# A six-stage transformer kernel: regrouped feed-forward, base products issued early, just-in-time self-attention projections

## The edit

- Feed-forward: the seven turns are grouped as (0), (1, 2), (3, 4), (5), (6) instead of (0, 1), (2, 3), (4, 5), (6). There are 40 row sums in place of 32, with the same matmuls in all. The load of the next turn's gate and up weights is issued ahead of the down weights of the present one, and the conversions of the weights are given units by tables.
- Self attention: only block 0 of the first pair is projected before the loop. The rest follows tables (`QK_AT`, `V_AT`, `ROWS_AT`). The evacuations of queries and values, and the split of the output weights, go to VectorE. The two batches of a pair alternate. There are 40 fillers fewer.
- Second cross attention: fewer fillers at the start, GpSimd's first splits in another order. At its end the last stage's base products of batches 0 to 3 stand between the last units, into banks kept over both stages, in place of 29 fillers.
- Last stage: the low-rank products first, five base banks, the last scale on ScalarE.
- First cross attention: the value weights are split in four pieces, five fillers fewer.

```diff
-                idle_products(pe, m, turn[:, 0:P], 9)
-                pe.wait_ge(s["v_lo"], 1)
+                idle_products(pe, m, turn[:, 0:P], 4)
...
-        qp, kvp, qt, kt, score, turn, mixed, rows = (pb(n) for n in ("qp", "kvp", "qt", "kt", "score", "turn", "mixed", "rows"))
+        qp, kvp, qt, score = m.late.bank
+        kt, turn, mixed, rows = (pb(n) for n in ("kt", "turn", "mixed", "rows"))
...
                     if t < 2:
                         roots(t)
-                        split_o(0, 2 * t)
-                        split_o(0, 2 * t + 1)
-                    if g <= G:
+                        split_o(0, t)
+                    if t == 2:
+                        split_o(0, 2)
+                        split_o(0, 3)
+                    if t == 3:
+                        split_kv(1, 0)
+                        split_kv(1, 1)
+                    if 4 <= t < B:
+                        split_q(1, b - 4)
+                        split_o(1, b - 4)
+                    if 1 < g <= G:
...
-                idle_products(pe, m, rows[:, 0:P], 5)
+                idle_products(pe, m, rows[:, 0:P], 2)
...
-                        idle_products(pe, m, rows[:, 0:P], 20)
+                        idle_products(pe, m, rows[:, 0:P], 0)
...
+                def base(b, read, n):
+                    pe.wait_ge(s["split_q"], PIECES_Q * G)
+                    pe.wait_ge(n4["lo"], b + 1)
+                    pe.wait_ge(s[read], n)
+                    for c in range(KC):
+                        three(pe, m.late.bank[b][:, :], m.xT_hi[:, c, b * P:(b + 1) * P], m.xT_lo[:, c, b * P:(b + 1) * P],
+                              q_hi[:, 0, c, :], q_lo[:, 0, c, :], c == 0, False)
+
                 scores(UNITS - 1)
+                base(0, "qn", UNITS)
                 out_rows(UNITS - 3)
...
-                idle_products(pe, m, qp[:, 0:P], 9)
+                pe.wait_ge(s["kn"], UNITS)
+                base(1, "v_lo", UNITS)
...
-                idle_products(pe, m, qp[:, 0:P], 6)
+                base(2, "qT", UNITS)
                 out_rows(UNITS - 1)
                 turn_batch(UNITS - 2)
-                idle_products(pe, m, qp[:, 0:P], 14)
+                base(3, "masked", UNITS)
                 turn_batch(UNITS - 1)
...
-TABLE = [(hb, k) for hb in range(2 * math.ceil(TILES / GROUP)) for k in range(min(GROUP, TILES - GROUP * (hb // 2)))]
+GROUPS = ((0,), (1, 2), (3, 4), (5,), (6,))
+HALVES = 2 * len(GROUPS)
+TABLE = [(hb, k) for hb in range(HALVES) for k in range(MT * len(GROUPS[hb // 2]))]
...
-        mid = {n: [n - LAG] for n in range(LAG, 25)}
-        end = {}
-        mid[25], end[25], mid[26], end[26], mid[27], end[27] = [20, 21], [22], [23], [24], [25], [26, 27]
+        mid = {3: [0, 1], 4: [2, 3], 5: [4, 5], 6: [6, 7], **{n: [n - 1] for n in range(9, 22)}, 22: [22], 23: [24, 25], 24: [26, 27],
+               25: [28, 29], 26: [30, 31], 27: [32, 33]}
+        end = {21: [21], 22: [23], 27: [34, 35]}
+        LATE = 4 * (HALVES - 1)
...
+        weight_units = {1: (1, 1, 2, 2), 2: (3, 4, 4, 5), 3: (6, 7, 8, 9), 4: (10, 11, 12, 13), 5: (14, 15, 16, 17), 6: (18, 19, 20, 21)}
+        down_units = {0: (1, 1, 1, 2, 2, 2), 1: (3, 3, 4, 5, 5, 6), 2: (7, 7, 7, 8, 8, 8), 3: (10, 10, 11, 12, 12, 13),
+                      4: (14, 14, 15, 16, 16, 16), 5: (18, 18, 19, 20, 20, 21), 6: (22, 22, 23, 24, 24, 25)}
...
                 for T in range(TURNS):
+                    if T < TURNS - 1:
+                        if T >= 2:
+                            sp.wait_ge(s["w"], KC * (T - 1))
+                        elif T == 1:
+                            sp.wait_ge(s["w_first"], KC)
+                        ffn_stage_inputs(sp, io, *stage[(T + 1) % 2], T + 1, s["ld_even" if T % 2 else "ld_odd"])
                     if T:
-                        if T >= 3:
-                            sp.wait_ge(s["w"], KC * (T - 2))
-                        elif T == 2:
-                            sp.wait_ge(s["w_first"], KC)
-                        ffn_stage_inputs(sp, io, *stage[T % 2], T, s["ld_odd" if T % 2 else "ld_even"])
                         sp.wait_ge(s["dn_sub"], T)
...
-                idle_products(pe, m, ring[RING - 2][:, 0:P], 7)
+                idle_products(pe, m, ring[RING - 2][:, 0:P], 2)
...
+    QK_AT = {0: (0, 1), 2: (0, 2), 4: (0, 3), 5: (1, 0), 6: (1, 1), 9: (1, 2), 12: (1, 3), 13: (2, 0), 14: (2, 1), 17: (2, 2),
+             20: (2, 3), 21: (3, 0), 22: (3, 1), 23: (3, 2), 24: (3, 3)}
+    V_AT = {1: 0, 3: 1, 7: 2, 8: 3, 15: 4, 16: 5, 25: 6, 28: 7}
+    ROWS_AT = {10: 0, 11: 1, 18: 2, 19: 3, 26: 4, 27: 5, 31: 6, 35: 7}
+    LAST_PAIR = B // 2 - 1
+
+    def unit(u):
+
+        p, k = u // (2 * AC), u % (2 * AC)
+        i, c = (k // AC, k % AC) if p == LAST_PAIR else (k % 2, k // 2)
+        return 2 * p + i, c
...
-        def evac_q(act, p, c, src):
-            return act.activation(qT[:, p % 2, c, :], src, ACT.Identity, bias=bias[:, 0, c:c + 1])
-
-        def evac_v(act, b, src):
+        def evac_q(dve, p, c, src):
+            dve.tensor_scalar(qT[:, p % 2, c, :], src, bias[:, 0, c:c + 1], None, ALU.add).then_inc(s["q"], 1)
+
+        def evac_v(dve, b, src):
...
-            act.activation(blocks[:, :, 0:AD], heads[:, :, 0, :], ACT.Copy)
-            act.activation(blocks[:, :, 2 * ROW - AD:2 * ROW], heads[:, :, 1, :], ACT.Copy).then_inc(s["vt"], 1)
+            dve.tensor_copy(blocks[:, :, 0:AD], heads[:, :, 0, :])
+            dve.tensor_copy(blocks[:, :, 2 * ROW - AD:2 * ROW], heads[:, :, 1, :]).then_inc(s["vt"], 1)
...
-                for c in range(AC):
-                    pair_qk(pe, 0, c, score4[:, c, 0:PAIR], None, s["q_lo"] if c == 0 else None).then_inc(s["proj"], 1)
...
+                pair_qk(pe, 0, 0, score4[:, 0, 0:PAIR], None, s["q_lo"]).then_inc(s["proj"], 1)
+                pair_qk(pe, 0, 0, None, score4[:, 1, 0:PAIR], s["k_lo"]).then_inc(s["proj"], 1)
...
-                    if t == 3 or 25 <= t < STEPS - 5:
+                    if t in (29, 30, 32, 33, 34):
                         pe.wait_ge(s["prT"], min(t - 2, UNITS))
                         idle_products(pe, m, turn[:, 0:P], 5)
...
-                    if t == 1:
-                        idle_products(pe, m, pv[:, 0:P], 10)
...
-        BANKS = 4
+        EARLY = 4
...
-        rows = [pb(f"rows{i}") for i in range(BANKS)]
-        small, turned = pb("small"), pb("turned")
+        rows = [*m.late.bank, pb("rows4")]
...
-                base(0)
+                low_rank(0)
                 pe.wait_ge(s["q"], 1)
...
-                for b in range(1, B):
+                base(EARLY)
+                for b in range(EARLY):
+                    adapted(b)
+                for b in range(EARLY + 1, B):
+                    adapted(b - 1)
                     base(b)
-                    adapted(b - 1)
                 adapted(B - 1)
...
+                for b in range(B):
+                    act.wait_ge(s["shift"], b + 1)
+                    act.activation(m.xtok[:, b, :], m.xtok[:, b, :], ACT.Identity, bias=shift[:, b:b + 1],
+                                   scale=m.rstd[:, b:b + 1]).then_inc(n5["x"], 1)
```

More of the change, by code:

```diff
@@ L55, with __init__ @@
 class Late:
-    def __init__(self, sb):
+    def __init__(self, sb, pb):
+        self.bank = [pb(f"late_bank{i}") for i in range(4)]
         self.q_hi, self.q_lo = (sb("late_" + n, [P, 2, KC, D], F32R) for n in ("q_hi", "q_lo"))
@@ L992, in _ @@
             def _(dve):
-                dve.wait_ge(s["v_hi"], 1)
-                dve.tensor_tensor(v_lo, raw_v, raw(v_hi), ALU.subtract).then_inc(s["v_lo"], 1)
+                for c in range(KC):
+                    dve.wait_ge(s["v_hi"], c + 1)
+                    dve.tensor_tensor(v_lo[:, c, :], raw_v[:, c, :], raw(v_hi[:, c, :]), ALU.subtract).then_inc(s["v_lo"], 1)
                 for c in range(KC):
@@ L1175, in project_kv @@
                     cols = slice(b * P, (b + 1) * P)
-                    if g == 0:
-                        pe.wait_ge(s["kv0_lo"], 1)
-                    elif b == 0:
+                    if g and b == 0:
                         pe.wait_ge(s["split_kv"], PIECES_KV * g)
@@ L1183, in project_kv @@
                     for c in range(KC):
+                        if u == 0 and c % 2 == 0:
+                            pe.wait_ge(s["kv0_lo"], c // 2 + 1)
                         last = three(pe, kvp[:, 0:KW], m.cT_hi[:, c, cols], m.cT_lo[:, c, cols],
@@ L1296, in _ @@
             def _(act):
-                act.activation(kv_hi[:, 0, :, :], raw_kv[:, :, :], ACT.Copy).then_inc(s["kv0_hi"], 1)
+                for i in range(2):
+                    act.activation(kv_hi[:, 0, 2 * i:2 * i + 2, :], raw_kv[:, 2 * i:2 * i + 2, :], ACT.Copy).then_inc(s["kv0_hi"], 1)
                 for i in range(2):
@@ L1347, in _ @@
             def _(dve):
-                dve.wait_ge(s["kv0_hi"], 1)
```

(96 more changed lines are left out.)

201 lines of the change are left out of this document (93 added, 108 removed).

## The computation

```python
x = _layernorm(x + _L0_attn_ref(x, ...))        # state-space mixer
x = _layernorm(x + _L0_xattn_ref(x, ctx, ...))  # cross attention, 16 heads
x = _layernorm(x + _L0_ffn_ref(x, ...))         # silu(x @ gate) * (x @ up) @ down, int weights, inner width 1792
x = _layernorm(x + _L1_attn_ref(x, ...))        # causal self attention, 32 heads of 16, alibi
x = _layernorm(x + _L1_xattn_ref(x, ctx, ...))  # cross attention, 32 heads, rms-normed q and k
x = _layernorm(x + _L1_ffn_ref(x, ...))         # x @ W.T + b + low-rank product with a routed scale per batch
```

## Baseline

| | before |
|---|---|
| median of three executions | 1679.01 us (1676.1 to 1681.4) |
| the profiled execution's own time | 1680.96 us |
| its span, first to last instruction | 1679.2 us |
| granted TensorE clock, mean | 0.982 |
| PE (TensorE matmul) busy | 1575.3 us (94%) |
| VectorE (DVE) busy | 932.6 us (56%) |
| ScalarE (ACT) busy | 803.6 us (48%) |
| GpSimd (POOL) busy | 769.3 us (46%) |

### Its profile

One profiled execution on the slowest core, in us unless ns is written; L12 is line 12 of the kernel. 1 busy time (PEld: TensorE's weight loads), 2 busy tenths in 40 slices (PEclk: granted clock), 3 DMA queues, 4 the chain that ended last, 5 costly groups with the idle time before them and its releaser, 6 DMA issues. The chain is left out here.

```text
span 1679.2 us, 29888 instructions
## 1 busy us (share of the span) xinstructions
PE 1575.3 (94%) x11188; PEld 1316.2 (78%) x11188; DVE 932.6 (56%) x1647; ACT 803.6 (48%) x2447; POOL 769.3 (46%) x625
## 2 busy tenths in 40 slices
PE   6999999999997699998999879999999999999978
PEld 3777897888886488878777678888888888888866
DVE  3847503333365778775667734555555555555755
ACT  3342325444443355536999724454454454544520
POOL 3403214343421788842533545555555545554423
PEclk9999999999999799999999999999999999999999
DMA  6100200010102552203000031101101101100001
GB/s 207 38 1 1 57 20 20 20 41 2 52 2 82 182 175 98 79 1 120 1 2 26 29 113 38 39 26 38 46 19 51 38 27 39 32 26 14 1 1 51
DMA packets 62258, 77.85 MB, mean 46 GB/s; under 512 B 12136, under 2 KB 41316, under 8 KB 62116
## 3 DMA queue, kind: packets, MB, share of 16 engines
q1 hardware_dynamic: 61652, 74.63, 13.9%
q0 software_dynamic: 464, 1.32, 0.3%
HBM read 73.85 MB, written 2.10 MB: 45 GB/s over the span
## 5 line engine op out<-in xcount | busy, mean ns | idle before, releaser
L1145 POOL TENSOR_TENSOR xa_rs<-xa_ms,minus_half 128x5 f32<-128x5 f32 x64 | 74.7, 1168 | 170.0 <-DVE xa_ms L1395 169.9
L1151 POOL TENSOR_TENSOR xa_prob<-xa_prob,xa_inv 128x512 f32<-128x512 f32 x64 | 66.7, 1042 | 136.2 <-DVE xa_inv L1362 136.2
L763 POOL TENSOR_TENSOR xa_prob<-xa_prob,xa_inv 128x1024 f32<-128x1024 f32 x32 | 60.7, 1896 | 140.8 <-DVE xa_inv L1023 140.8
L1342 ACT ACTIVATE xa_prob<-xa_prob,xa_peak 128x128 f32<-128x128 f32 x256 | 99.7, 391 | 41.9 <-DVE xa_peak L1406 41.9
L1390 DVE TENSOR_REDUCE xa_ssq<-pre 128x4 f32<-128x512 f32 x64 | 43.9, 686 | 135.6 <-ACT pre L1328 135.6
L1699 DVE SCALAR_TENSOR_TENSOR ff_acc<-ff_ring,ff_sT,ff_acc 128x512 f32<-128x512 f32 x140 | 100.4, 747 | 21.6 <-ACT ff_acc L1653 12.7
L1599 PE MATMUL ff_ring<-xT_hi,ff_w 128*128 128x512 f32 x224 | 91.7, 410 | 18.1 <-DVE ff_acc L1699 13.5
L100 PE MATMUL xa_qp<-late_q_hi,xT_hi 128*128 128x512 f32 x256 | 107.2, 419 | 0.0
L1328 ACT ACTIVATE pre<-xa_qp 128x512 f32<-128x512 f32 x64 | 38.2, 597 | 142.6 <-PE xa_qp L102 142.6
L100 PE MATMUL xa_rows<-late_o_hi,xa_out_hi 128*128 128x512 f32 x256 | 102.6, 401 | 1.9 <-DVE xtok L1369 1.9
L2092 ACT ACTIVATE pre<-pre,sa_peak 128x128 f32<-128x128 f32 x256 | 99.2, 397 | 9.5 <-DVE sa_peak L2131 9.3
(11 more groups left out here) (415 smaller groups left out, 5054.6 us busy)
## 6 DMA issues: line engine op xcount, KB each, us to landing
pre<-in_wq SPq DMA_DIRECT2D x8, 1024.0 KB, 5.8
late_raw_o<-in_wo SPq DMA_DIRECT2D x8, 1024.0 KB, 5.2
ff_dn_q<-in_down_w SPq DMA_DIRECT2D x7, 512.0 KB, 3.8
ff_dn_z<-in_down_z SPq DMA_DIRECT2D x7, 512.0 KB, 4.9
ff_dn_s<-in_down_s SPq DMA_DIRECT2D x7, 512.0 KB, 6.1
pre<-in_wq SPq DMA_DIRECT2D x16, 192.0 KB, 3.5
pre<-in_wo SPq DMA_DIRECT2D x16, 192.0 KB, 3.9
pre<-in_xT SPq DMA_DIRECT2D x2, 1024.0 KB, 13.7
```

Source lines behind the costliest of these rows:

```text
L763: pool.tensor_tensor(prob[:, t % 3, :, :], prob[:, t % 3, :, :], bc(inv[:, t % 3, :], 2, [P, Q, KEYS]), ALU.mult).then_inc(s["norm"], 1)
L1145: pool.tensor_tensor(rs[:, :], ms[:, :], m.minus_half[:, 0:Q + 1], ALU.pow).then_inc(s["rs"], 1)
L1151: pool.tensor_tensor(prob[:, u % 2, :, :], prob[:, u % 2, :, :], bc(inv[:, u % 2, :], 2, [P, Q, S]), ALU.mult).then_inc(s["norm"], 1)
L1342: last = act.activation(prob[:, u % 2, h, :], prob[:, u % 2, h, :], ACT.Exp, bias=peak[:, u % 2, h:h + 1], accum_out=total[:, u % 2, h:h + 1])
```

## Expected

TensorE, 94% busy, was taken to set the time, so only its idle time and fillers could go. Terms of 11, 13, 6, 12 and 1 us sum to 43 us: 1636 us, 1620 to 1655 in 8 of 10 cases.

## Timing with the edit

The edit saved 1.6% of the run time.

The kernel takes 1650.17 us (1649.28 to 1652.54), against 1677.78 us for the kernel before in the same comparison: a ratio of 0.9835, 95% interval 0.9814 to 0.9855, 27.6 us less.

The account below looks back on a forecast made before the run.

Parts of the forecast that it names:

- Fillers as gain: Self attention and second cross attention: removed fillers counted as time saved, at 0.28 us (40 fillers) and 0.25 us (23 fillers) each.
- three of its terms: Filler counts: self attention 40 fillers, 11 us; second cross attention start 23 fillers, 6 us; its end 29 fillers, 7 us.
- The strongest case for a slower kernel: Waits outlast fillers, clock falls, PE waits for VectorE's evacuations; only base products still gain, 20 us added: 1690 us; slower 0.03.
- Self attention, 13 us forecast: Self attention: 40 fillers go (11 us) as 30 us of projections move into gaps; evacuations on VectorE relieve ScalarE; 13 us.
- Feed-forward, 11 us forecast: Feed-forward start: a one-turn group gives PE two more units and early row sums; DMA still limits; 11 us gain.
- Base products, 20 us moved and 12 us of gain forecast: Second cross attention's end, last stage: 20 us of base products replace 29 fillers (7 us) and idle time; 12 us gain.
- Start of the second cross attention, 6 us forecast from fillers: Second cross attention, start: 23 fillers go at 0.25 us each, 6 us gain.

## Afterwards

### Why the prediction was right in direction and too large in size

The forecast was 1636 us, from a sum of 43 us; the time is 1650.2 us, 27.6 us less than before. That idle time of TensorE would go at the start of feed-forward and at the end of the second cross attention was right. **The main cause of the gain is at both ends of the second cross attention.** First, GpSimd no longer works through splits that nobody needs yet before its first softmax product: with its old order put back alone the kernel took 1658.95 us, 8.8 us more, and TensorE waited 7.2 us for that product instead of 0.2. Second, four base products of the last stage stand in the waits at the end of the stage before it: with them put back into the last stage, and the 29 fillers into their old places, it took 1657.99 us, 7.8 us more. If the two add up, they make 16.6 of the 27.6 us. The rest was not taken apart by a run; in the traces it lies in feed-forward and self attention (443.1 us for both before, 435.0 after) and in the first cross attention (2.2 us).

The steps of the prediction, one by one:

- *Fillers as gain.* The prediction counted fillers that go at 0.25 to 0.28 us each, 24 us over three of its terms. This is the step that failed. With the 102 fillers taken out of the kernel before, and nothing else, the time rose by 12.6 us, to 1689.4 us. The fillers had stood in waits, and the waits stayed (the one ahead of the second cross attention's first softmax turn grew from 2.7 to 7.2 us). In addition the granted clock fell to 0.76 at the ends of both attention stages, so that part of the matmuls there ran at 1.2 GHz in place of 2.4; over the whole execution the lower level took 94 us in place of 60. Beside that kernel the changed one is 39 us faster: that is what the new order earns, and part of it pays for the clock that the fillers had kept. The Trainium skill says on its page "TensorE: Matmul & The Clock Gate", section "HAM oscillation — how this bites in real kernels", that a TensorE which waits between bursts falls back to the half clock and begins the next burst slow. The trace agrees: the mean clock was 0.972 without the fillers and 0.982 with them.
- *The strongest case for a slower kernel* in the prediction was this very fall of the clock, together with waits for evacuations on VectorE. The fall came true for the fillers alone, and not for the whole change, whose mean clock is 0.983: where the base products took the fillers' places the window ahead of the last stage (1600 to 1620 us) shows 0.93. In self attention it came true in part, with 13.8 us at 1.2 GHz in place of 6.8. The waits for VectorE are not shown: TensorE waits 6.9 us for the evacuation of the keys, and still 6.1 us with the other evacuations back on ScalarE.
- *Self attention, 13 us forecast, 2.9 measured.* The largest miss. The forecast had 30 us of projections move from ahead of the loop into gaps that fillers held. By the lengths of their records the moved ones are 31 us (72 matmuls of 256 columns at 0.29 us and 24 of 512 at 0.40), but by the spacing of their starts 14 us (at 0.12 and 0.23 us); and the loop did start 11.3 us earlier, 16.0 us behind the stage's first matmul instead of 27.3. But the loop itself grew from 170.7 to 178.7 us, a unit of it (one batch, eight heads) from 5.50 to 5.76 us on average: 8.0 of the 11.3 us came back, so most of the projections had not fallen into gaps. Part of that is the fillers again: with them alone taken out the loop of the kernel before took 174.3 us. The prediction read ScalarE (18.7 of 20 us) and TensorE (19.5) as full and expected relief of ScalarE to help. Moving work from ScalarE to VectorE changed nothing in sum: with the evacuations (the copies out of the projection bank) of queries and values back on ScalarE the kernel took 0.7 us more, because some units grew and those in which VectorE has a norm to do shrank. Leaving out 14.4 us of projection matmuls did not shorten the loop either, which took 180.0 us. A chain through one projection bank and the queues of ScalarE, TensorE and VectorE may pace the units. It is read from the trace and was not tested by breaking it, so the cause stays open.
- *Feed-forward, 11 us forecast, 5.3 measured.* TensorE's waits of 13.5 us, in which VectorE stood 7.1 and 6.1 us for the loads of the second and third turn's weights, became 5.9 us as meant, but the early row sums brought 5.4 us of waits for the down weights. Shortening GpSimd's scaling of those left the wait at 5.4 us, and GpSimd waited longer for VectorE (16.9 us in place of 13.1). That VectorE and the loads (330 GB/s in that stretch, 209 before) stand behind it is likely and was not tested.
- *Base products, 20 us moved and 12 us of gain forecast; 11.2 moved and 9.3 us gained in the trace.* The mechanism was right and the size was off: the forecast summed the lengths of records, 0.415 us on average, of matmuls that overlap. Their starts are 0.23 us apart, so the twelve of one base product are 2.8 us and four base products 11.2 us. The Trainium skill, "Perfetto Trace Analysis", section "Per-instruction lifecycle: what the profiler-reported window actually captures", says that a TensorE end time is computed from the size of the instruction. The 0.40 us lengths at 0.23 us spacing agree.
- *Start of the second cross attention, 6 us forecast from fillers, 9.5 us in the trace*, by GpSimd's order, which the prediction did not price. It was the largest single gain, and the forecast had it too small and for a wrong reason. That this term and the one before it add up to 18 us, and the traces show 18.8, is luck.
- Some 1.6 us of the span's difference lie in the first stage, which the change does not touch (its clock was 0.83 in one 20 us stretch before and 1.00 after); the medians differ by 27.6 us, the two spans by 30.7.

### What to carry to other kernels

Look at what a filler stands in for before counting it: take the fillers out alone, and if the time does not fall, price the wait that is behind them, and the clock that they keep. At the start of a pipelined stage, look through each in-order queue for work that is not needed yet and stands ahead of what the bottleneck waits for; here ten operations on GpSimd, moved behind one product, were worth 9 us. Cost a run of matmuls by the spacing of their starts, not by the lengths of their records, which nearly doubled two terms of the forecast (20 us for 11, 30 for 14). And a share of busy time near 100% on an engine does not say that it alone sets the pace: here work moved from ScalarE to VectorE, and TensorE work left out, each changed the time by less than 1 us.

### What the runs showed of the hardware

- Matmuls of 512 columns whose records last 0.39 to 0.40 us start 0.23 us apart where the granted clock is 1.00 (2.4 GHz), and 0.43 us apart in the first 3 us behind the last stage's barrier of the changed kernel, where it is 0.50 (1.2 GHz).
- The same feed-forward code took 223.2 us in the changed kernel, and 220.2, 220.4, 223.3 and 221.3 us in the four kernels that differ from it in other stages alone. The clock stood at 1.2 GHz for 20.5, 14.9, 17.1, 20.5 and 13.7 us of it.
